# Attention output by four query groups, DMA placement and compact row-sum inversion in an AdaLN transformer block

### Which function is being tuned?

```python
scores = einsum('bihd,bjhd->bhij', q, k) + slopes[:, None, None] * alibi
probs  = softmax(scores, axis=-1)
out    = einsum('bhij,bjhd->bihd', probs, v).reshape(b, t, e)
x      = x + ga * (einsum('bte,fe->btf', out, Wo) + bo)
h      = layernorm(x) * (1 + cb) + sb          # then the feed-forward part
```

### What does the change do?

PV gives each of the four column groups 256 queries and sums all eight key tiles in place, so no merge is left; the moving side of a matmul becomes 256 wide instead of 512 and there are twice as many. V's 16 channels are followed by 16 ones columns, so each group holds 16 rows of output and 16 equal rows of sums. ScalarE copies 256 columns into one of two buffers. For heads 0 to 11 a DMA stores them in DRAM; in the step of head 14 their sums are gathered (96 x 128), inverted by VectorE, stored, and broadcast back by DMA into the layout of the projection, beside the outputs. Heads 12 to 15 are placed from SBUF by small DMAs, four for the outputs and four for the inverted sums of each head. VectorE multiplies the two arrays; the transposes and their copies are gone.

```diff
 # SyncE
+            def store_o(i, c):
+                sp.wait_ge(o_evac, at(i, c) + 1)
+                sp.dma_start(os_rows[at(i, c)].rearrange("r (g n) -> g r n", g=G), o_sb[:, c % 2, :]).then_inc(o_stored[c % 2], 16)
+            def invert_sums():
+                for s in range(2):
+                    sp.wait_ge(o_stored[s], 16 * H_LOOP // 2)
+                sp.dma_start(sum_c[:], os_rows[:, D, :].rearrange("h (a n) -> h a n", n=P)).then_inc(sums_in, 16)
+                half = P // D
+                sp.dma_start(attT[:, 0, :], os_rows[0:half, 0:D, :]).then_inc(att_in, 16)
+                sp.dma_start(attT[0:P // 2, 1, :], os_rows[half:H_LOOP, 0:D, :]).then_inc(att_in, 16)
+                sp.wait_ge(sums_done, 1)
+                sp.dma_start(inv_rows.rearrange("h (a n) -> (h a) n", n=P), sum_c[:]).then_inc(inv_stored, 16)
+                sp.wait_ge(inv_stored, 16)
+                for k, (first, last) in enumerate(((0, half), (half, H_LOOP))):
+                    sp.dma_start(inv[0:(last - first) * D, k, :],
+                                 inv_rows[first:last].unsqueeze(1).broadcast_to([last - first, D, T])).then_inc(att_in, 16)
+            def place(eng, h, part):
+                r, to = P // 2 + D * (h - H_LOOP), (attT, inv)[part]
+                for g in range(G):
+                    src = (o_sb, o_inv)[part][32 * g + D * part:32 * g + D * part + D, h % 2, :]
+                    eng.dma_start(to[r:r + D, 1, QG * g:QG * g + QG], src).then_inc(last_in[h - H_LOOP], 16)
...
+                if output and not (isinstance(i, int) and 4 * i + c > H_LOOP):
+                    store_o(i, c - 1)
+                elif output:
+                    sp.wait_ge(o_evac, at(i, c))
+                    place(sp, 4 * i + c - 1, 0)
...
+                if isinstance(i, int) and 4 * i + c == H_LOOP + 2:
+                    invert_sums()
+                if isinstance(i, int) and 4 * i + c > H_LOOP + 1:
+                    last = 4 * i + c - 1
+                    for h in (last - 1, last) if last == H_LOOP + 1 else (last,):
+                        sp.wait_ge(last_inv, h - H_LOOP + 1)
+                        place(sp, h, 1)
...
+            sp.wait_ge(last_inv, H - H_LOOP)
+            place(sp, H - 1, 1)
 # ScalarE
             def evac_o(i, c):
                 act.wait_ge(pv_done, at(i, c, k=4) + 4)
-                if not (is0(i) and c == 0):
-                    act.wait_ge(ot_ready, at(i, c) + 1)
-                act.copy(o_sb[:], ps_o).then_inc(o_evac, 1)
+                if not (isinstance(i, int) and 4 * i + c < 2):
+                    if isinstance(i, int) and 4 * i + c >= H_LOOP + 2:
+                        act.wait_ge(last_in[4 * i + c - 2 - H_LOOP], 16 * 2 * G)
+                    else:
+                        act.wait_ge(o_stored[c % 2], (i * 2 + c // 2) * 16)
+                act.copy(o_sb[:, c % 2, :], ps_o[:, 0:QG]).then_inc(o_evac, 1)
...
+            act.wait_ge(o_evac, H)
+            for g in range(G):
+                act.dma_start(attT[P - D:P, 1, QG * g:QG * g + QG], o_sb[32 * g:32 * g + D, 1, :]).then_inc(last_in[-1], 16)
 # VectorE
+                    if not maxima and probabilities and q == 2:
+                        h = 4 * i + c
+                        for n in (h - 2, h - 1) if h == H_LOOP + 2 else (h - 1,):
+                            invert_last(n)
+                    if not maxima and probabilities and q == 7 and 4 * i + c == H_LOOP + 2:
+                        invert_sums()
...
+            def invert_sums():
+                dve.wait_ge(sums_in, 16)
+                dve.reciprocal(sum_c[:], sum_c[:]).then_inc(sums_done, 1)
+            def invert_last(h):
+                dve.wait_ge(o_evac, h + 1)
+                if h >= H_LOOP + 2:
+                    dve.wait_ge(last_in[h - 2 - H_LOOP], 16 * 2 * G)
+                dve.reciprocal(o_inv[:, h % 2, :], o_sb[:, h % 2, :]).then_inc(last_inv, 1)
+            def normalise(rows, k, cols):
+                dve.tensor_tensor(attT[rows, k, cols], attT[rows, k, cols], inv[rows, k, cols], ALU.mult).then_inc(att_done, 1)
             steps(dve, step)
-            normalise(3, 3)
+            dve.wait_ge(att_in, 16 * 4)
+            normalise(slice(0, P), 0, slice(0, T))
+            normalise(slice(0, P // 2), 1, slice(0, T))
+            invert_last(H - 1)
+            for h in range(H_LOOP, H):
+                dve.wait_ge(last_in[h - H_LOOP], 16 * 2 * G)
+            for t in range(0, NT, 2):
+                normalise(slice(P // 2, P), 1, slice(P * t, P * t + 2 * P))
 # TensorE
-                    for ch in range(NCH):
-                        r = 32 * (2 * n + ch)
-                        last = pe.matmul(ps_o[r:r + 32], v_st[:, c % 2, j, :], probs[:, j % 4, CH * ch:CH * ch + CH],
-                                         start=(pair == 0), stop=(pair == 3))
+                    for g in range(G):
+                        last = pe.matmul(ps_o[32 * g:32 * g + 32, 0:QG], v_st[:, c % 2, j, :],
+                                         probs[:, j % 4, QG * g:QG * g + QG], start=(j == 0), stop=(j == NT - 1))
...
-            def merge_o(i, c):
...
-            for t in range(NT + 1):
-                if t < NT:
...
-                        last = pe.transpose(ps[:, att_banks[t % 3], k * P:k * P + P],
-                                            attn[:, t // TC, t % TC, k * P:k * P + P], ident[:])
...
+            for t in range(NT):
+                pe.wait_ge(att_done, 3 + t // 2)
+                if t >= 4:
+                    pe.wait_ge(x2_done, t - 3)
+                for k in range(KE):
+                    last = pe.matmul(ps[:, y1_banks[t % 4], 0:E], attT[:, k, t * P:t * P + P], wo_sb[:, k, :],
+                                     start=(k == 0), stop=(k == KE - 1))
+                last.then_inc(y1_ready, 1)
```

More of the change, by code:

```diff
@@ L24 @@
 D = E // H
-VW = D + 1
+G = 4
+QG = T // G
+H_LOOP = 12
+N_SUM = H_LOOP * NT
 CH = 512
@@ L74, in host_constants @@
     qrows = np.stack(rows * 3 + [r * (t % P) for r in rows] * 3)
[L75 to L78, removed]
     return {
@@ L86, in host_constants @@
         "triangle": bf16_bits(np.concatenate([np.triu(np.ones((P, P)), 1), np.ones((P, P))], 1)),
-        "route": np.concatenate([merge] + [np.broadcast_to(r, (P, r.shape[-1])) for r in (
+        "route": np.concatenate([np.broadcast_to(r, (P, r.shape[-1])) for r in (
             np.arange(NX), P * np.arange(NT), np.arange(NTAB), np.arange(P),
@@ L115, in adaln_block @@
         m_rows = dram("m_rows", [H, R_M, NT, P], BF16)
+        os_rows = dram("os_rows", [H_LOOP, 2 * D, T], F32)
+        inv_rows = dram("inv_rows", [H_LOOP, T], F32)
         xn_rows = dram("xn_rows", [T, E], F32)
@@ L173, in adaln_block @@
         triangle = sb("triangle", [P, 2, P], BF16)
-        route = sb("route", [P, NCH * VW + NX + NT + NTAB + P + 1 + NT * TOPK])
-        merge = route[:, 0:NCH * VW]
+        route = sb("route", [P, NX + NT + NTAB + P + 1 + NT * TOPK])
         dist = sb("dist", [P, W_DIST])
@@ L198, in adaln_block @@
         probs = sb("probs", [P, 4, T])
[L199 to L203, removed]
+        o_sb = sb("o_sb", [P, 2, QG])
+        o_inv = sb("o_inv", [P, 2, QG])
+        sum_c = sb("sum_c", [N_SUM, P])
+        attT = sb("attT", [P, KE, T])
+        inv = hT
+        al_rest = attT[:, 0, :]
         xn = v_all
         late = carver(bias_t[:].rearrange("p s n -> p (s n)"))
-        attT = late([P, 3, KE, P])
         shift2 = late([P, TC])
@@ L260, in adaln_block @@
         ps_misc = ps[:, 7, :]
-        att_banks, y1_banks = (0, 1, 6), (2, 3, 7)
-        ps_ot = ps_misc[:, 0:TC * NCH * VW].rearrange("p (t c d) -> p t c d", t=TC, c=NCH)
+        y1_banks = (0, 1, 2, 3)
         x_in = [sem("x_in0"), sem("x_in1")]
@@ L321, in adaln_block @@
         o_evac = sem("o_evac")
-        ot_ready = sem("ot_ready")
-        ot_recip = sem("ot_recip")
-        ot_used = sem("ot_used")
+        o_stored = [sem("o_stored0"), sem("o_stored1")]
+        sums_in = sem("sums_in")
+        sums_done = sem("sums_done")
+        inv_stored = sem("inv_stored")
+        att_in = sem("att_in")
+        last_inv = sem("last_inv")
+        last_in = [sem(f"last_in{h}") for h in range(H_LOOP, H)]
+        att_done = sem("att_done")
         settled = sem("settled")
@@ L333, in adaln_block @@
         w_done = sem("w_done")
-        attT_ready = sem("attT_ready")
-        attT_evac = sem("attT_evac")
         y1_ready = sem("y1_ready")
@@ L498, in _ @@
             sp.wait_ge(qk_stored[1], 16 * 6)
+            def store_o(i, c):
[19 more added lines that the diff above has]
+                    eng.dma_start(to[r:r + D, 1, QG * g:QG * g + QG], src).then_inc(last_in[h - H_LOOP], 16)
             def step(i, c):
-                _, rows, _, _ = kind(i, c)
+                _, rows, _, output = kind(i, c)
                 if not isinstance(i, int) or 2 <= 4 * i + c + 3 < H:
@@ L670, in _ @@
             call_table(ACT.Sqrt)
-            for t in range(6):
```

(37 more changed lines are left out.)

### Where does the old version spend its time?

One profiled execution on the slowest core, in us unless ns is written; L12 is line 12 of the kernel. 1 busy time (PEld: TensorE's weight loads), 2 busy tenths in 40 slices (PEclk: granted clock), 3 DMA queues, 4 the chain that ended last, 5 costly groups with the idle time before them and its releaser, 6 DMA issues.

```text
span 523.3 us, 9250 instructions
## 1 busy us (share of the span) xinstructions
PE 446.1 (85%) x2167; PEld 231.3 (44%) x2168; DVE 321.5 (61%) x1035; ACT 255.7 (49%) x407; POOL 227.2 (43%) x257
## 2 busy tenths in 40 slices
PE   4896779999999999999999888278999999999800
PEld 1773123433343434343343357234666666666500
DVE  3754988878988888888975135862434343333346
ACT  1275516777766766677667645103333333333211
POOL 5576892333332223333313000023767676766322
PEclk8699858999999999999999987558999999999955
DMA  7727546433322322233312102001222222223074
GB/s 198 260 61 228 186 158 227 121 104 108 104 72 91 103 86 91 93 105 106 103 57 67 42 1 81 1 20 51 86 81 89 81 75 78 83 82 71 0 253 148
DMA packets 29407, 53.02 MB, mean 101 GB/s; under 512 B 5144, under 2 KB 14030, under 8 KB 29383
## 3 DMA queue, kind: packets, MB, share of 16 engines
q1 hardware_dynamic: 20119, 30.35, 17.5%
q0 software_dynamic: 8720, 21.87, 14.5%
q10 hardware_dynamic: 544, 0.53, 0.3%
HBM read 38.47 MB, written 16.22 MB: 105 GB/s over the span
## 4 chain that ended last, share of the span: by engine, by line
PE 69%; DVE 9%; DMA 9%; issue 6%; SPq 4%; ACT 1%; DVEq 0%; POOL 0%; POOLq 0%; ACTq 0%
PE ps L1489 14%; PE ps L1335 12%; PE ps L1371 11%; PE ps L1348 9%; PE ps L1499 8%; PE ps L1394 3%; PE ps L1480 2%; DMA w_dn<-in_Wk 2%; PE ps L1473 2%; DVE x_sb L1191 2%; DMA al_rows<-w_gu 2%; SPq L471 2%; DMA k_st<-z_rows 1%; DMA m_rows<-m_row 1%; PE ps L1434 1%
## 5 line engine op out<-in xcount | busy, mean ns | idle before, releaser
L986 DVE CUSTOM_DVE_ANT_0 junk<-ps,bias_t 128x512 bf16<-128x512 f32 x256 | 172.6, 687 | 48.7 <-PE ps L1335 46.7
L634 ACT ACTIVATE probs<-ps 128x1024 f32<-128x1024 f32 x128 | 130.4, 1025 | 80.2 <-PE ps L1357 37.1
L1335 PE MATMUL ps<-k_st,q_st 96*128 96x512 bf16 x256 | 102.7, 403 | 17.3 <-DVE mx L986 10.6
L1489 PE MATMUL ps<-w_gu,probs 128*128 x188 | 81.8, 558 | 0.0
L872 POOL DMA_INDIRECT probs<-xn_rows,bias_t x47 | 48.0, 1022 | 77.1 <-DVE bias_t L1162 61.9
L1348 PE MATMUL ps<-q_st,k_st 123*128 123x512 bf16 x256 | 78.4, 388 | 2.8 <-DMA q_st<-m_rows 2.6
L1335 PEld LDWEIGHTS ps<-k_st,q_st 96*128 96x128 bf16 x256 | 26.0, 101 | 103.2 <-DVE mx L986 85.0
L1371 PE MATMUL ps<-probs,v_st 128*32 128x512 f32 x512 | 68.2, 605 | 0.6 <-ACT probs L634 0.6
L1176 DVE TENSOR_TENSOR probs<-probs,ps 128x224 f32<-128x224 f32 x47 | 18.2, 388 | 81.4 <-ACT probs L710 81.4
L879 POOL DMA_INDIRECT z_rows<-probs,bias_t x47 | 48.0, 1021 | 37.3 <-DVE probs L1183 19.7
L766 POOL COPY v_st<-v_all 128x128 f32 (+1 forms) x16 | 4.6, 290 | 127.5 <-PE ps L1371 127.4
(11 more groups left out here) (193 smaller groups left out, 566.3 us busy)
## 6 DMA issues: line engine op xcount, KB each, us to landing
k_st<-k_rows SPq DMA_DIRECT2D x32, 192.0 KB
w_gu<-in_gate_proj POOLq DMA_DIRECT2D x16, 224.0 KB, 3.0
w_gu<-in_up_proj POOLq DMA_DIRECT2D x16, 224.0 KB, 3.4
w_dn<-in_down_proj POOLq DMA_DIRECT2D x16, 224.0 KB, 3.5
q_st<-q_rows SPq DMA_DIRECT2D x16, 192.0 KB
k_st<-z_rows SPq DMA_DIRECT2D x4, 512.0 KB, 5.7
al_rows<-w_gu SPq DMA_DIRECT2D x1, 1536.0 KB, 9.1
k_st<-al_rows SPq DMA_DIRECT2D x32, 48.0 KB
```

The source lines that it names most:

```text
L634: act.activation(probs[:, j % 4, :], ps_st[j % 2].rearrange("p b n -> p (b n)"), ACT.Exp).then_inc(exp_done, 1)
L986: dve.tensor_tensor_reduce(junk[:, half, :], ps_max[half], bias_t[:, g % 2, off:off + CH], 1.0, -3.0e38, ALU.add, ALU.max, mx[:, g % 2, q, ...
L1335: pe.matmul(ps_max[half], q_st[0:R_QK, s, q * P:q * P + P], k_st[0:R_QK, 0, s, CH * half:CH * half + CH], start=True, stop=True).then_inc( ...
L1489: last = pe.matmul(ps[:, 2 + c % 2, 0:2 * INTER], xT[:, c % 2, kk, :], w_gu[:, bass.ds(e, 1), kk, :].rearrange("p x n -> p (x n)"), start= ...
```

### What were the times without the change?

| what | before |
|---|---|
| time, median of 3 | 529.36 us |
| the profiled execution's own time | 524.99 us |
| its span | 523.3 us |
| PE busy (share of the span) | 446.1 us (85%) |
| DVE busy | 321.5 us (61%) |
| ACT busy | 255.7 us (49%) |
| PE busy in 150 to 200 us, within the heads | 48.06 of 50 us, granted clock 1.00 |
| DVE busy there | 41.93 of 50 us |
| ACT busy there | 34.86 of 50 us |
| PV matmuls L1371 | 512 records, mean 605 ns, overlapping in four column groups |

### Faster or slower?

The kernel now needs 1.6% more time.

The kernel after takes 537.52 us (median of 9 runs, 534.38 to 538.69), the kernel before 528.85 us on the same chips (10 runs, 524.78 to 530.6). The ratio is 1.0164, 95% interval 1.0133 to 1.0196: the change costs 8.7 us. The profiled executions are 538.28 us after and 524.99 us before, so the two traces differ by more, 13.3 us, as the profile of before is of one of its quickest runs. Times are medians of all runs; ratios and their intervals go by the fast runs alone.

What follows compares the result with a forecast made beforehand. The prediction took TensorE to set the pace within the heads, busy 48.06 of 50 us. Its terms, -13.8 + 3 + 7 + 1.5 = -2.3 us, gave about 527 us, between 518 and 536.

Steps and rivals of the forecast that it cites:

- The merge of the even and odd key tiles: Within the heads: merge holds TensorE's queue 0.92 us; fifteen merges before the last head's end give back 13.8 us.
- PV in twice as many matmuls: PV within the heads: twice the matmuls and weight loads add 0.05 us to each of 64 bursts, plus 3 us.
- The copy of head 14 stands for the placement of head 12: End of the heads: head 12 placed after some 11 us, copy due after about 4; ScalarE stands, plus 7 us.
- After the last copy: Very end: 3.3 us to the projection becomes about 5; slower first projection tiles, rest faster without transposes; together plus 1.5 us.
- The clock: After the stall, through head 15 and projection: TensorE's clock stays low, some 7 us more, ending at 534 us.

### Why was the prediction wrong?

The forecast was 527 us, 518 to 536, more likely faster than not; measured were 537.52 us, 8.7 us slower than before. The main cause of the outcome is the trip of heads 0 to 11 through DRAM, the loads of their outputs and the inversion of their row sums: it is issued only in the step of head 14, behind the load of head 15's maxima, and takes 20 us from the gather of the sums to the landing of the broadcast inverses, of which TensorE stands 15.7 us within head 15. With the trip begun one step earlier, the same transfers and the same arithmetic, the kernel took 522.69 us (4 runs), 14.8 us less than the change as made and faster than the kernel before (ratio 0.9873, 0.9778 to 0.9967). The inversion is the larger part and not the whole: with it left out and the loads of the outputs where they were, the kernel took 527.29 us and TensorE still stood 5.8 us.

**The merge of the even and odd key tiles, which the change removes, -13.8 us: the price of a head was right, the total a little large.** A head takes 13.78 us instead of 14.69 (187.96 to 202.65 in the trace of before), 0.91 us less where 0.92 was forecast. Over the 13 heads that the two traces allow to compare it came to 9.6 us, where 13 times 0.92 is 12.0: in four of the first heads TensorE waited 0.36 to 0.73 us for the load of the maxima, issued 3.1 to 3.4 us behind their store there and about 2 us behind it in the later heads.

**PV in twice as many matmuls, +3 us: wrong, it costs nothing.** Sixteen records of 256 columns take 1.07 us as eight of 512 did. The 0.05 us a burst behind this term came from no row; the columns are the same, and twice the matmuls and weight loads did not lengthen the burst.

**The copy of head 14 stands for the placement of head 12, +7 us: the mechanism was right, the size was off, and this is the step that turned the sign.** ScalarE may copy head 14's output out of PSUM only when head 12's output and inverted sums, in the same buffers, have been placed, and their placement stands in SyncE's queue behind the whole inversion. The forecast assumed 11 us from the load of the maxima to the placement; it took 21.4 us from the gather's issue, right behind that load, so the gap became 15.7 us instead of 7, which by itself turns a sum of -2.3 us into +6.4. The 11 us were not added up either: the pieces named, gather, store and placement at 1.52 to 3.19 us each and twice 768 KB at 4.6 us, make 13.8 to 18.8 us one after another. In the trace the 21.4 us are 2.6 for the gather, 1.0 for the reciprocal, 6.7 for the store and 11.1 from the first broadcast's issue to the copy; the eight issues of the placements, 5.03 us of the queue, lie within these 11.1. Two terms were too small. The store of the inverted sums was taken as one of the small transfers of 1.52 to 3.19 us and took 6.7 us, with the loads of 768 KB of outputs issued ahead of it in the same queue. The broadcasts of 768 KB were priced at 4.6 us by the rate of one large transfer, and in the kernel with buffers of their own for the last heads they took 10.5 us from first issue to landing: 75 GB/s, where the transfer of 1536 KB took 9.7 us in the kernel after, 162 GB/s. The placements behind them in the queue did not land sooner. The DMA engines during that time in the kernel after, 295 to 307 us in 40 slices (busy share in tenths):

```profile
DMA  0000003145656455555565333322223221000000
```

They are busy to four to six tenths, then two or three, and never full. The Trainium skill, "DMA: Bandwidth & Descriptors", section "Why a DMA increments its semaphore by 16 and not by 1", says that a transfer uses the largest number of engines, at most 16, that divides the outermost dimension of both sides. In DRAM that dimension is 8 heads for one transfer and 4 for the other, in the loads and in the broadcasts alike. Engines busy by about half and then by about a quarter agree with it, but no run changed that dimension alone, and the 1536 KB transfer, a store to DRAM, differs in its direction too, so this cause of the low rate is argued and not shown.

That the wait on the buffer was not the cause by itself is shown by two runs. With a buffer of its own for each of the last four heads the gap in head 15 went and 14.8 us of waiting ahead of the projection came in its place, at 529.41 us. With the placements moved ahead of the inversion in the queue the kernel took 534.9 us, and VectorE stood 8.7 us in order for the gathered sums, with TensorE idle for 5.6 us behind it. Whichever engine was freed, the next one waited for the same round trip.

**After the last copy, +1.5 us: the direction was right, the size too small.** From the copy to the projection it is 6.48 us instead of 3.30, plus 3.2 us, where about 5 us had been forecast. One reciprocal of 128 x 256 takes 1.76 us, three issues on SyncE's queue 0.5 to 0.6 us each, and the last transfer 1.79 us from its issue to its landing. The projection itself takes 9.9 us in both traces (306.96 to 316.86 before with the transposes in between, 322.73 to 332.58 after without them, at a granted clock of 0.72), so it neither lost nor gained. The end is not the main cause: it is the same 6.48 us with the inversion begun one step earlier, and that kernel is faster than before.

**The clock, named as the strongest way to a slower end (534 us), was there but is not the cause.** In the kernel after, the granted clock was 0.50 (1.2 GHz) from 300 to 310 us; TensorE had stood idle from 291.5 to 307.2 us, and the first PV burst behind that took 1.94 us against 1.07, the next one, at 311.25 us, 1.07 us again. From head 15's first PV burst to the copy of its output it is 9.06 us against 8.22 before, so some 0.8 us in that stretch and not the 7 us that this way had been given. With the inversion begun one step earlier the clock was 0.96 from 290 to 300 us, and with a buffer for each of the last heads 1.00.

### What carries over to other kernels?

When a step on TensorE is replaced by a trip through DRAM, write out the trip as a chain (gather, compute, store, wait, broadcast), price every link with the transfers that stand ahead of it in the same queue, and begin it when its inputs are ready and not where its result is used: here a start 29 us earlier was worth 14.8 us. Begin the bulk loads early too, since small transfers issued behind them in the queue land late: in the kernel without the inversion the copy still came 11.6 us after the first of these loads. Engines that work in order pass such a wait on, so look which engine stands next before a buffer is added or an order turned. Price a broadcast or a load by a transfer of the same shape and direction: 768 KB of broadcasts ran here at 75 GB/s, where a store of 1536 KB ran at 162.

### What did the runs show that was not expected?

- PV in four column groups of 32 takes the same 1.07 us a pair with 16 records of 256 columns and with 8 of 512, fp32.
- A reciprocal on VectorE took 1.75 us for 128 x 256 fp32 and 0.95 us for 96 x 128, and a multiplication of 64 x 256 only 0.42 us. The Trainium skill, "VectorE: DVE Perf Modes", section "Walkthrough: the 8-slice pipeline in each mode", says that the reciprocal is an iterative divide with a repeat count of 8; that it was over four times as slow for the same number of columns goes the same way.
- A placement of 16 KB between two places of SBUF took SyncE 0.5 to 0.6 us to issue, against 0.26 to 0.32 us for a transfer of the 6 KB of the maxima there; eight placements took 5.03 us of the queue.
- With the inversion begun one step earlier the 6 KB store of the maxima took 6.68 us, with GpSimd's loads of weights and the broadcasts issued before it; in the kernel after it took 3.2 us, behind the same loads of weights and without the broadcasts. The Trainium skill, "DMA: Bandwidth & Descriptors", section "Issuing engines are not separate DMA queues", says that transfers of all issuing engines run on the same 16 engines and interleave; the longer store agrees with it.
